# Adjacency loaded by column halves, second row spread through diagonals, and fc_t's second half ahead of fp's first two heads

**Profile.** The page is one execution under the profiler, slowest core; times in us unless marked ns, Lnnn a source line. Parts: engine busy times, 40 slices in busy tenths (PEclk is TensorE's granted clock), DMA queues, the critical chain, the costliest instruction groups (busy, mean ns, idle before and its releaser), DMA issues.

```text
span 199.5 us, 3893 instructions; the slowest of 8 cores (198.5 to 199.5 us)
## 1 busy us (share of the span) xinstructions
PE 193.5 (97%) x1559; PEld 186.4 (93%) x1559; DVE 171.3 (86%) x343; ACT 70.6 (35%) x161; POOL 13.3 (7%) x23
## 2 busy tenths in 40 slices
PE   7899999999999999999999999999999999999992
PEld 7899899999999999999999999999999899887892
DVE  0936599999999999999999997867788799999585
ACT  2508290400400304140040040003755894963441
POOL 1150000400000000000000042001111000000000
PEclk9999999999999999999999999999999999999999
DMA  5999449404030120300400000000120011000003
GB/s 149 234 325 333 156 78 335 180 3 105 0 108 0 57 52 0 108 0 0 110 0 0 3 0 0 3 0 0 24 33 14 8 20 15 3 0 0 0 0 105
DMA packets 8304, 12.78 MB, mean 64 GB/s; under 512 B 5152, under 2 KB 5984, under 8 KB 7648
## 3 DMA queue, kind: packets, MB, share of 16 engines
q1 hardware_dynamic: 8064, 12.26, 20.9%
q10 hardware_dynamic: 224, 0.30, 0.4%
HBM read 11.47 MB, written 0.56 MB: 60 GB/s over the span
## 4 chain that ended last, share of the span: by engine, by line
PE 93%; DMA 4%; SPq 1%; issue 0%; DVE 0%; ACT 0%
PE banks L563 58%; PE banks L611 9%; PE banks L663 5%; PE banks L681 4%; DMA fc_t<-in_fc_t 4%; PE banks L725 2%; PE banks L652 2%; PE banks L474 1%; PE banks L475 1%; PE banks L476 1%; PE banks L455 1%; PE banks L461 1%; PE banks L486 1%; PE banks L588 1%; PE banks L581 1%; PE banks L449 1%
## 5 line engine op out<-in xcount | busy, mean ns | idle before, releaser
L563 PE MATMUL banks<-values,ring 128*128 128x129 f32 x1024 | 116.2, 275 | 0.1
L563 PEld LDWEIGHTS banks<-values,ring 128*128 128x128 f32 x1024 | 115.2, 192 | 0.3 <-issue 0.2
L1042 DVE SCALAR_TENSOR_TENSOR ring<-r_row,p_col,adj_t 128x1024 f32<-128x1024 f32 (+2 forms) x72 | 70.6, 1043 | 3.7 <-PE banks L563 3.5
L789 ACT ACTIVATE values<-banks,v_scale 128x128 f32<-128x128 f32 x48 | 13.0, 381 | 31.3 <-PE banks L476 31.3
L1065 DVE SCALAR_TENSOR_TENSOR y<-banks,rden,y 128x128 f32<-128x128 f32 x64 | 17.6, 343 | 0.4
L1042 DVE SCALAR_TENSOR_TENSOR ring<-banks,p_col,adj_t 128x512 f32<-128x512 f32 (+1 forms) x17 | 10.9, 712 | 2.7 <-DMA adj_t<-in_adj_t 2.2
L731 ACT ACTIVATE values<-v_col 128x8 f32<-128x8 f32 x8 | 1.4, 212 | 32.7 <-PE banks L476 32.1
L1166 DVE TENSOR_TENSOR ring<-ring,adj_t 128x1024 f32<-128x1024 f32 x8 | 9.8, 1220 | 0.5 <-ACT ring L909 0.5
L731 ACT ACTIVATE kern_hi_tiles<-ring 128x1024 fp32r<-128x1024 f32 x8 | 8.5, 1060 | 4.3 <-DVE ring L1166 4.2
L1175 DVE TENSOR_TENSOR kern_lo_tiles<-ring,kern_hi_tiles 128x1024 fp32r<-128x1024 f32 x8 | 9.8, 1220 | 0.0
L611 PE MATMUL banks<-conv_hi 128*128 128x256 f32 (+1 forms) x34 | 8.4, 285 | 0.0
(11 more groups left out here) (218 smaller groups left out, 270.1 us busy)
## 6 DMA issues: line engine op xcount, KB each, us to landing
adj_t<-in_adj_t SPq DMA_DIRECT2D x4, 1024.0 KB, 14.4
r_row<-r_rows SPq DMA_DIRECT2D x7, 512.0 KB, 4.9
layer<-in_raw SPq DMA_DIRECT2D x1, 1472.0 KB, 11.1
fc_t<-in_fc_t SPq DMA_DIRECT2D x2, 256.0 KB, 6.3
out_t<-ring SPq DMA_DIRECT2D x4, 128.0 KB, 1.8
fp<-in_fp SPq DMA_DIRECT2D x1, 384.0 KB, 8.6
late<-in_late SPq DMA_DIRECT2D x1, 368.0 KB, 11.6
ring<-x_blocks SPq DMA_DIRECT2D x16, 20.0 KB, 1.9
```

The source lines that it names most:

```text
L563: last = pe.matmul(o_block(j, i), block(scores, first + i), values[h % 4][:, t, :], start=(t == 0 and i % 3 == 0), stop=(t == T - 1), skip ...
L789: act.activation(values[h % 4][:, t, 0:D], slot_b[:, (2 * i + h % 2) * D:(2 * i + h % 2 + 1) * D], ACT.Copy, scale=v_scale[:, t, h:h + 1]) ...
L1042: last = dve.scalar_tensor_tensor(out=ring[:, tile_slot(j, t), span], in0=rows[:, span.start - cols.start:span.stop - cols.start], scalar= ...
```

**Old kernel.**

| | us |
|---|---|
| time, median of 3 runs | 201.1 (200.82 to 201.2) |
| the profiled execution's own time | 201.25 |
| its span on the slowest core (core 6) | 199.5 |
| spans of the 8 cores | 198.5 to 199.5 |
| PE busy | 193.5 (97% of the span) |
| DVE busy | 171.3 (86%) |
| ACT busy | 70.6 (35%) |

**Task.**

```python
h = relu(layernorm(x))                        # x: 1024 x 128 on each core
# layer 0, graph attention with H = 8 heads of 128 columns
feat_proj = (h @ fc_w + fc_b) by heads
logits = feat_proj @ q_w + q_b + (feat_proj @ k_w + k_b).T
attn   = softmax(leaky_relu(logits + (1 - adj) * -1e9, 0.01))   # 1024 x 1024 a head
x = x + sigmoid(concat(attn @ feat_proj) @ fp_w + fp_b + h)
# layer 1: conv branch (1 and 17 taps), distance kernel exp(-dist), messages, a GRU cell
x = x + GRU([x_conv, exp(-dist) @ msg], relu(layernorm(x)))
```

**Change tried.**

- fc_t's second half is issued ahead of fp's first two heads, and TensorE uses it (`score_weights(1)`, `score_bias`) ahead of `first_value_weights`; ScalarE copies the products in the same order.
- The adjacency is still four transfers of 1 MB, now each of four key tiles by one half of the query columns: both of job 0's ahead of both of job 1's. They go ahead of the last part of vecs.
- The second half of head 0's row is no longer spread by four fp32 matmuls against the identity. ScalarE writes diagonal blocks (the identity scaled by a column of r), in a high and a low fp32r part, and TensorE multiplies a matrix of ones with them: two fp32r matmuls of 512 columns, at key tile 6 of job 0 and no longer at tile 4.
- 14 instead of 16 matmuls warm up TensorE before the first wait, and `turn_features(1)` goes in two steps later in the convolution.

```diff
-WARM_UP = (16, 2)
+WARM_UP = (14, 2)
...
+        ones_r = sb("ones_r", [P, P], F32R)
+        r0_hi, r0_lo = sb("r0_hi", [P, T // 2], F32R), sb("r0_lo", [P, T // 2], F32R)
...
+        diag_hi, diag_lo = h0_hi[:, 0:HALF], h0_lo[:, 0:HALF]
...
             sp.dma_start(half(fc_cols, 0), half(fc_t_in, 0)).then_inc(fc_loaded[0], 16)
+            sp.dma_start(half(fc_cols, 1), half(fc_t_in, 1)).then_inc(fc_loaded[1], 16)
             sp.dma_start(fp_cols[:, 0:2 * D], fp_in[:, 0:2 * D]).then_inc(fp_loaded[0], 16)
-            sp.dma_start(half(fc_cols, 1), half(fc_t_in, 1)).then_inc(fc_loaded[1], 16)
             sp.dma_start(fp_cols[:, 2 * D:], fp_in[:, 2 * D:]).then_inc(fp_loaded[1], 16)
+            for i in range(2):
+                for k in range(2):
+                    tiles = slice(k * T // 2, (k + 1) * T // 2)
+                    sp.dma_start(half_of_tiles(adj_t, tiles, i), half_of_tiles(adj_t_in, tiles, i)).then_inc(adj_loaded[2 * i + k], 16)
             sp.dma_start(vecs[:, VEC_FIRST + P:], vecs_in[:, VEC_FIRST:]).then_inc(vecs_loaded[1], 16)
-            for i in range(T // 2):
-                sp.dma_start(adj_t[:, 2 * i:2 * i + 2, :], adj_t_in[:, 2 * i:2 * i + 2, :]).then_inc(adj_loaded[i], 16)
...
-            def spread_rows(i):
-                pe.wait_ge(r_col_ready, 1)
-                if i == 1:
-                    pe.wait_ge(values_ready, T)
-                for t in range(T // 2):
-                    column = r_col[:, 0, i * T // 2 + t:i * T // 2 + t + 1]
-                    last = pe.matmul(block(r0_ps[i], t), column.to_broadcast([P, P]), ident, start=True, stop=True)
-                last.then_inc(r0_product, 1)
+            def spread_last_rows():
+                pe.wait_ge(values_ready, T)
+                pe.wait_ge(diag_ready, 1)
+                pe.matmul(r0_ps[1], ones_r[:, :], diag_hi, start=True, stop=False)
+                pe.matmul(r0_ps[1], ones_r[:, :], diag_lo, start=False, stop=True).then_inc(r0_product, 1)
...
-            first_value_weights()
             turn_h0(3)
             score_weights(1)
             score_bias()
+            first_value_weights()
...
-                    attend(j, {4: [turn_query_rows, lambda: spread_rows(1)]} if j == 0 else {})
+                    attend(j, {4: [turn_query_rows], 6: [spread_last_rows]} if j == 0 else {})
...
-                    51: [lambda: first_conv(1)], 54: [lambda: turn_features(1)]}
+                    51: [lambda: first_conv(1)], 56: [lambda: turn_features(1)]}
...
-            act.wait_ge(w_product, 1)
-            copy(w_val[:, 0:2, :].rearrange("p h d -> p (h d)"), w_first_ps).then_inc(w_val_ready, 1)
             act.wait_ge(h0_turned, 2)
             act.activation(half(h0_t, 1), half(slot_b, 1), ACT.Relu).then_inc(h0_t_ready[1], 1)
             act.wait_ge(kq_product, 2)
             copy(w_kq.rearrange("p (i h) -> p h i", i=2), w_kq_ps[:, :, 0:2]).then_inc(w_kq_ready, 1)
+            act.wait_ge(w_product, 1)
+            copy(w_val[:, 0:2, :].rearrange("p h d -> p (h d)"), w_first_ps).then_inc(w_val_ready, 1)
...
+                    if h == 0 and t == 1:
+                        copy(r0_hi[:, :], r_col[:, 0, T // 2:T]).then_inc(r0_hi_ready, 1)
+                        copy(ones_r[:, :], ones[:, :])
...
+            def diagonals():
+                for cols, buf in ((r0_hi, diag_hi), (r0_lo, diag_lo)):
+                    if buf is diag_lo:
+                        act.wait_ge(r0_split, 1)
+                    for t in range(T // 2):
+                        last = act.activation(block(buf, t), ident, ACT.Copy, scale=cols[:, t:t + 1].bitcast(F32))
+                last.then_inc(diag_ready, 1)
+
             scale_values(0)
+            diagonals()
             store_query_rows()
             scale_values(1)
+            act.wait_ge(r0_product, 2)
             copy(h0_hi, h0_t[:, :]).then_inc(h0_hi_ready, 1)
...
-                    if j == 0 and t % 2 == 0:
-                        dve.wait_ge(adj_loaded[t // 2], 16)
+                    if h == 0 and t % (T // 2) == 0:
+                        dve.wait_ge(adj_loaded[2 * j + t // (T // 2)], 16)
...
+                        if j == 0 and t == 2:
+                            dve.wait_ge(r0_hi_ready, 1)
+                            dve.tensor_tensor(r0_lo[:, :], r_col[:, 0, T // 2:T], r0_hi[:, :].bitcast(F32), ALU.subtract)\
+                               .then_inc(r0_split, 1)
```

More of the change, by code:

```diff
@@ L252, in build @@
         fc_loaded, fp_loaded = ([sem(f"{name}_loaded{i}") for i in range(2)] for name in ("fc", "fp"))
-        adj_loaded = [sem(f"adj_loaded{i}") for i in range(T // 2)]
+        adj_loaded = [sem(f"adj_loaded{i}") for i in range(4)]
         late_loaded, raw_loaded = sem("late_loaded"), sem("raw_loaded")
@@ L273, in build @@
         r0_product, w_rest_ready = sem("r0_product"), sem("w_rest_ready")
+        r0_hi_ready, r0_split, diag_ready = sem("r0_hi_ready"), sem("r0_split"), sem("diag_ready")
         r_loaded = [sem(f"r_loaded{i}") for i in range(R_ROWS)]
@@ L314, in half, with half_of_tiles @@
             return buf[:, i * HALF:(i + 1) * HALF]
+        def half_of_tiles(buf, tiles, i):
+            return buf[:, tiles, i * HALF:(i + 1) * HALF]
         def tile_slot(j, t):
@@ L477, in pair_values, with spread_first_rows @@
                 last.then_inc(z_ready, 1)
-            def spread_rows(i):
+            def spread_first_rows():
                 pe.wait_ge(r_col_ready, 1)
-                if i == 1:
-                    pe.wait_ge(values_ready, T)
                 for t in range(T // 2):
-                    column = r_col[:, 0, i * T // 2 + t:i * T // 2 + t + 1]
-                    last = pe.matmul(block(r0_ps[i], t), column.to_broadcast([P, P]), ident, start=True, stop=True)
+                    last = pe.matmul(block(r0_ps[0], t), r_col[:, 0, t:t + 1].to_broadcast([P, P]), ident, start=True, stop=True)
                 last.then_inc(r0_product, 1)
+            def spread_last_rows():
[3 more added lines that the diff above has]
+                pe.matmul(r0_ps[1], ones_r[:, :], diag_lo, start=False, stop=True).then_inc(r0_product, 1)
             def score_weights(part):
@@ L519, in _ @@
             second_values(0)
-            spread_rows(0)
+            spread_first_rows()
             second_values(1, 2, 3)
```

**Effect.** Change in run time: +0.4%.

The changed kernel takes 201.87 us (median of 6 runs, 201.58 to 202.25) against 201.08 us before: a ratio of 1.004, with a 95% interval of 1.003 to 1.005. It is slower by 0.8 us, where 0.6 us less had been forecast.

What follows compares the result with a forecast made beforehand. The prediction took TensorE to set the end (busy 97% of the span, 93% of the chain of waits). Start +0.45, job 0 -0.8, turn of the features -0.2: about 0.6 us less, so 200.5 us, range 199.8 to 201.2 us.

Steps and rivals of the forecast that it cites:

- the diagonals as copies that end in time: Job 0: the diagonals are eight more ScalarE copies, which end before tile 6 is due; no cost was given.
- Job 0's wait and half of the spread leave the path, 0.8 us: Job 0 on TensorE: 0.28 us of standing still goes, and the second half's spread falls from 1.16 to 0.62 us.
- the 0.28 us that TensorE stood still: Job 0: TensorE's stand behind VectorE's 1.17 us wait for the third adjacency transfer, predicted to go.
- Job 1's halves have time to land: Adjacency loads: job 0 needs only the first two transfers, so job 1's arrive in time; no cost was given.
- The start costs 0.4 to 0.5 us: Before the scores: value weights (0.69 us) and their copy (0.38 us) now follow fc_t's wait, less 0.2 overlap and 0.4 earlier landing.
- the gain against it: At the start: fc_t's second half lands 0.4 us earlier, with fp's 131 KB no longer ahead of it.
- The wait of 0.80 us: At the start: TensorE's wait for fc_t's second half in the kernel before, ending at 10.14 us.
- the two warm-up matmuls fewer: At the start on TensorE: they give nothing, since the load ends this stretch.
- Moving the turn of the features, perhaps 0.2 us: Features turned two steps later in the convolution: may take out a short wait, perhaps 0.2 us saved.
- The other side that the prediction named: Start loses 0.9 us as fc_t lands no earlier; late diagonals cost 0.5 us at tile 6 and job 1: 201.6 us; slower 0.13.
- the two gains: The predicted savings: 0.8 us in job 0 on TensorE and 0.2 us from moving the turn of the features.

**Why the prediction was wrong: a fetch behind the last instruction, and a second chain through VectorE.**

The change made the kernel 0.8 us slower (201.87 against 201.08 us, ratio 1.004, 1.003 to 1.005); the forecast was 0.6 us faster.

**The main cause lies outside the profiled span, and no term of the sum looked there.** The diagonals add ten activations and some waits to ScalarE's program. With them, a block of 8 KB of instructions is fetched on some cores 2.0 us after the kernel's last instruction, for 0.5 us, and the time less the slowest core's span goes from 1.75 to 2.29 us: 0.54 of the 0.8 us. The prediction priced the diagonals as copies that end in time, and gave what lies outside the span no term. With the diagonals undone the time less the span was 1.72 to 1.82 us in every run; with the diagonals kept and ScalarE's program made 19 instructions shorter elsewhere it was 1.70 to 1.77 us and the fetch was gone; with only the adjacency's transfers put back the fetch stayed, and the time less the span was up to 2.39 us. Thirteen copies of no use, put into ScalarE's program in the kernel before, brought such a fetch 0.7 us earlier, and it cost nothing. So what is shown is that the length of ScalarE's program decides whether and when this fetch comes, and that about half a microsecond of time goes with the late one and none with the early one. Which step of the program's end waits for it isn't shown. Taking the fetch away wasn't shown to bring the whole time down either: with the shorter program the ratio to before was 1.0013 (0.9989 to 1.0037).

The Trainium skill (Runtime: NRT & Kernel Launch, section "Instruction fetch mechanics") says that crossing a block boundary costs one tail-bump of a DMA and is "mostly hidden". For the blocks fetched inside the span the traces agree: between 40 us and the end TensorE has no wait on the slowest core of either kernel, and on the other cores of the changed kernel its only one is 0.2 us, for a copy of ScalarE's. For the fetch behind the last instruction they don't: 2.29 us between span and time in place of 1.75 us.

**"Job 0's wait and half of the spread leave the path, 0.8 us": the step that failed in the span.** TensorE saved less, and kept little of it. The spread did go from about 1.0 to about 0.5 us. But the 0.28 us that TensorE stood still were read from one core: such a wait stands on two of the eight (0.3 and 0.4 us). From job 0's start to the pair of values behind job 1 the mean core took 15.78 us in place of 16.08 us, 0.30 us less, and at job 2's start 0.07 us was left. The prediction priced TensorE alone. In this stretch VectorE makes job 1's tiles, a split of h0, the first addition to the residual and a split of the weights, one after the other, and TensorE needs the last of them. VectorE's waits in jobs 0 and 1 didn't shrink (2.44 us before, 2.49 us after, mean of 8 cores): the waits for the adjacency in job 0 went on five cores (0.15 to 0.67 us on the other three), and a wait of 1.6 to 1.9 us ahead of job 1 came. On six cores it ended with the second half of the row, which is now spread at key tile 6, and on two, the slowest among them, with the adjacency's third transfer. VectorE finished job 1 at 30.32 us in place of 30.17 us.

**"Job 1's halves have time to land": they didn't.** With the spread put back to key tile 4, VectorE still waited 0.76 to 1.50 us ahead of job 1 for the first of them, on seven of the eight cores. The same bytes went in 9600 packets in place of 8064, and from 7 to 11.5 us they moved at 170 to 229 GB/s, where the eight cores had 251 to 325 GB/s before, and 284 to 317 GB/s with whole rows put back. The store of the query rows, issued behind them, landed after 5.5 us in place of 1.8 us, the load of head 1's row was issued at 27.2 us in place of 24.6 us (mean), and on the worst cores VectorE waited 1.0 to 1.2 us for it. With whole rows put back the store took 1.8 us and job 2 began 0.30 us earlier. With the halves alone in the kernel before the ratio was 1.0013 (0.9999 to 1.0026). The mean core is hardly slower for it, but cores differ in how late the row is, and the time is that of the slowest. That this makes the other 0.25 us or so of the loss fits the spans (slowest core 199.75 us in the changed kernel; 199.1 us with whole rows put back and 199.55 us with the halves alone, on a chip where the kernel before had 199.4 us), but the intervals of single parts all touch 1, so its size stays open. The Trainium skill (DMA: Bandwidth & Descriptors, section "Measured (HBM→SBUF, 128 partitions, SWDGE, issued from GpSimd)") advises transfers of 1 MiB or more for three quarters of the peak. The traces show that this size alone doesn't hold the rate here: both kernels have 1 MB transfers, and the same window has 185 GB/s on one's slowest core and 308 GB/s on the other's.

**"The start costs 0.4 to 0.5 us": the cost right, the gain against it too small and for another reason.** The value weights and their copy did move onto the path: from the start of the products with fc_t's second half to the scores it is 2.26 us in place of 1.32 us. But these products began 0.88 us earlier on the mean core (8.74 in place of 9.62 us), not 0.4 us, so that the scores began only 0.06 us later. On most cores the load wasn't what held them. The wait of 0.80 us was read from the one core where it was longest: on the other seven it was 0.22 us or less, and on five of them there was none. Most of the 0.88 us (0.65 us, from the first half's products to the second's) is what TensorE had no longer to do or to wait for in between, mainly the value weights; the other 0.23 us is that the first half's products began at 7.44 us in place of 7.67 us. That is the place of the two warm-up matmuls fewer, which the prediction put at nothing: the five kernels with 14 of them begin there at 7.37 to 7.62 us, the three with 16 at 7.67 to 7.92 us. No run takes them alone.

**"Moving the turn of the features, perhaps 0.2 us": no gain, rather a small loss.** From job 2's start to the end the mean core takes 163.40 us before and 163.48 us after. At the first distance products TensorE now waits 0.2 us for a copy of the turned features, on six of the eight cores. All five kernels with the later turn have this wait, on three to six cores, and none of the three with the earlier one has it on any; no run moves the turn alone.

**The other side that the prediction named** (fc_t landing no earlier, and the diagonals late for tile 6 and job 1) is not what happened, though its time of 201.6 us was closer (its terms, with the two gains kept, add up to 201.5 us). TensorE used fc_t's second half 0.88 us earlier and didn't wait at tile 6: on the slowest core the diagonals were written by 21.6 us and used at 23.6 us. Job 1 was held up all the same, because the spread comes at tile 6 and not because the diagonals came late. What is left of the change with whole rows and the shorter program gave 0.9987 (0.9963 to 1.0012), so a gain of 0.26 us in the mean core's span may be real; it isn't shown in the time.

**What to carry to other kernels.**

Compare time less span before reading any span: when two kernels differ there, look for fetches of instructions behind the last instruction, and see whether a few instructions more or fewer on one engine move them. Where a change frees the busiest engine in a stretch, follow the other engine's chain to the same point before booking the gain; here VectorE stood right behind TensorE and got a new wait in exchange for the old ones. Read a wait on all cores before pricing its removal: of the two waits of TensorE that were counted here, one stood on two cores of eight, and the other was 0.22 us or less on seven. Cutting the load by columns took away most of VectorE's waits in job 0, but made 9600 packets of 8064, and the later parts and a small store issued beside them came late.

**What the runs showed of the hardware that had not been expected.**

- A fetch of an 8 KB block of instructions can come after a kernel's last instruction. Where it began 1.3 us behind it, span and time lay 1.70 to 1.82 us apart, as without it; where it began 2.0 to 2.1 us behind it, they lay up to 2.35 and 2.39 us apart in the two kernels that had it, about 0.5 us more. In both profiled executions with the late fetch only cores of even number had it (0, 2 and 4; 2, 4 and 6); why isn't known, and nor is it known which end-of-program step it holds up.
- A 32 KB store issued while 1 MB loads were under way took 1.8 to 2.2 us with the loads in whole rows, and 3.3 to 5.5 us with the same bytes in half rows, over the cores of all kernels.
- Two fp32r matmuls of 512 columns with a matrix of ones spread a row in about 0.5 us of TensorE's time, where four fp32 matmuls took 1.0 us; what they cost is on ScalarE, 2.6 us for eight diagonal blocks.
